# Reordering the roundings of the second norm, the issue of the accumulator's first values, and the splitting of expert weights in a one-core vision block with mixture of experts

## The chip, the cores and the metric

The kernel runs on one core of a Trainium2 chip. The metric is the device time in microseconds of one execution; lower is better. The engines are TensorE (PE, matrix products), VectorE (DVE), ScalarE (ACT), GpSimd (POOL) and SyncE (SP), which only issues transfers.

## The reference, cut to what matters

32 images are cut into 36 patches each, which makes 1152 tokens of width 256: nine tiles of 128. The second half of the block is what the change is in.

```python
h = patches @ W_proj.T + b_proj + pos_emb                  # 1152 x 256
h = h + attention(layernorm(h))                            # 16 heads, polynomial scores
x = layernorm(h)
scores = softmax(x @ gate_w.T)                             # 8 experts
topk_w, topk_i = top_k(scores, 2)
comb = zeros((T, 8)).at[arange(T)[:, None], topk_i].add(topk_w)
y = 0
for e in range(8):                                         # hidden width 704
    y = y + comb[:, e:e+1] * ((silu(x @ w1[e]) * (x @ w3[e])) @ w2[e])
out = h + y + (silu(x @ sw1) * (x @ sw3)) @ sw2            # shared expert, hidden width 384
```

## The kernel before

All engines run one hand-written program each, in order; they meet at named counters (semaphores). `act.wait_ge(s("y_add"), n)` holds ScalarE until the counter y_add has reached n. What stands behind a waiting instruction in the same engine's program waits too. A transfer belongs to the queue of the engine that issues it.

**Second norm (about 97 to 117 us).** For each tile T of nine VectorE adds the attention's output (line 595), takes the statistics (599, 603), ScalarE makes the deviation (`std_dev`, 464), VectorE its reciprocal (607) and applies the norm (611), which writes xh2 tile T and counts xh2_s. TensorE transposes the tile and makes the router's logits. ScalarE copies the transposed tile (`x2_ev`, 515). For the experts the tile is also kept as two 16-bit numbers: ScalarE rounds it (`x2_high`, 519, counts x2_hi) and GpSimd subtracts the rounded value (420), which leaves the rest; GpSimd then writes both to a table of tokens in memory (422). ScalarE's order is x2_ev(T-1), std_dev(T+1), x2_high(T-1). GpSimd waits, besides for x2_hi, for the next tile's xh2_s.

**Routing (117 to 137 us).** A chain of small VectorE operations chooses two experts for each token and sorts the tokens into 25 blocks of 128, each with one expert. Block b's expert is at most b.

**Shared expert (137 to 160 us).** TensorE works on the nine tiles; VectorE adds the result to the residual (`y_add`, 817). After y_add of tile T the tile goes to the output in memory as the accumulator's first value (`acc_init`, 542); in the kernel before ScalarE issues it.

**Expert blocks (160 to 322 us).** For block b: GpSimd gathers 128 rows (425), SyncE turns them (`turn_x`, 304, counts x_t), TensorE makes the two hidden products in two halves (`up`, lines 895 to 897, three passes each for the 16-bit pairs; counts bg0, bg1), ScalarE applies Silu (559), VectorE multiplies (848), ScalarE rounds (566), VectorE makes the rest (861, 863), SyncE turns the result (`turn_hid`, 323), TensorE makes the output product (`down`), VectorE weights and evicts it (`y_ev`, 856, two buffers), and GpSimd scatters it with addition into the output (444); the first scatter waits until all nine first values have landed. TensorE's order is up(b), down(b-2). GpSimd gathers four blocks ahead: gather(b+4) waits until block b's rows have been turned. SyncE's order for block b is turn_x(b+2), turn_hid(b), then the loads of LOADS_AT[b].

**Expert weights.** Each expert's weights are six chunks: 0 and 1 are w1, 2 and 3 w3, 4 and 5 w2. A chunk is loaded in 32 bits into one of 16 stages (`load_chunk`, 246; a load waits until the chunk that was in this stage before has been split), rounded by ScalarE (`chunk_hi`, 256) and its rest made by VectorE (`chunk_lo`, 262, counts w_lo). 10 of the 48 chunks are split during the attention and 18 beside the shared expert; the other 20 are split in the blocks' slots as IN_BLOCK says: the first chunk of a block's slot directly behind VectorE's product of that block (and on ScalarE ahead of its Silu), the others behind the rest and the eviction. up(b), for b below 8, waits for all six chunks of expert b.

Of the kernel before, what the change touches and what calls it, by code (L numbers as in the profile page):

```python
# [23 lines left out]
TILES = TOK // P  # L24
# [6 lines left out]
E, HID, SHID = 8, 704, 384  # L31
# [13 lines left out]
CHUNKS = E * 6  # L45
IN_ATTENTION = 10
IN_SHARED = (0, 0, 2, 3, 3, 3, 3, 2, 2)
IN_BLOCK = (3, 3, 3, 3, 3, 3, 2)
STAGES = 16
HP = PD // 2  # L50
STAGE_OF = ((0, 1, 2) * 3 + (0,) + (3, 4, 5, 6, 7, 0, 1, 2) + (11, 12, 13, 14, 15) + (3, 4, 5, 6, 7, 0, 1, 2)
            + (11, 12, 13, 14, 15) + 2 * (8, 9, 10, 0, 1, 2))
LOADS_AT = ((39, 40, 41), (), (42,), (43, 44, 45), (46, 47))
AHEAD = 4


# [6 lines left out]
def vit_moe(nc, x, w_proj, b_proj, pos_rows, w_att, gate_t, w1, w2, w3, sw1, sw2, sw3, out):  # L63

    ctx = ExitStack()
    with ctx:
        def sb(name, shape, dt=F32):
            return ctx.enter_context(nc.sbuf_tensor(name, shape, dt))
# [6 lines left out]
        acc = out  # L75
# [28 lines left out]
        hres = sb("hres", [P, TILES, D])  # L104
# [82 lines left out]
        def s(name):  # L187
            if name not in S:
                S[name] = sem(name)
            return S[name]  # L190
# [78 lines left out]
        def beside_block(b):  # L269
            first = CHUNKS - sum(IN_BLOCK[b:])  # L270
            return range(first, first + IN_BLOCK[b])
        assert IN_ATTENTION + sum(IN_SHARED) + sum(IN_BLOCK) == CHUNKS

        def tokens(T):
            return slice(T * P, (T + 1) * P)
# [63 lines left out]
        def _(pool):  # L339
# [75 lines left out]
            pool.dma_start(x2d[TOK:TOK + P, :], xh2[:, 0, :].bitcast(F16)).then_inc(s("zero_done"), 16)  # L415

            for T in range(TILES):
                pool.wait_ge(s("xh2_s"), min(T + 2, TILES))
                pool.wait_ge(s("x2_hi"), T + 1)
                nc.gpsimd.tensor_tensor(xhl[:, T, 1], xh2[:, T, :], xhl[:, T, 0], ALU.subtract).then_inc(s("x2_lo"), 1)  # L420
                pool.wait_ge(s("x2_lo"), T + 1)
                pool.dma_start(x2d[tokens(T), :], xhl[:, T].rearrange("p h d -> p (h d)")).then_inc(s("x2_out"), 16)
# [8 lines left out]
            for b in range(AHEAD):  # L431
                gather(b)

            for b in range(BLOCKS + 2):
                if b + AHEAD < BLOCKS:
                    pool.wait_ge(s(f"x_t{b % 2}"), 16 * (b // 2) + 16)
                    gather(b + AHEAD)
                if b >= 2:
                    if b == 2:
                        pool.wait_ge(s("acc_init"), 16 * TILES)  # L440
                    else:
                        pool.wait_ge(s("acc_add"), 16 * (b - 2))
                    pool.wait_ge(s("by_ev"), b - 1)
                    pool.indirect_dma_start(acc, bass.IndirectOffsetOnAxis(row_of[:, b - 2:b - 1], 0),  # L444
                                            ysb[:, b % 2, :], None, compute_op=ALU.add).then_inc(s("acc_add"), 16)

        @block.scalar
        def _(act):
# [64 lines left out]
            def x2_ev(T):  # L513
                act.wait_ge(s("x2_tr"), T + 1)
                nc.scalar.activation(x2T[:, T].rearrange("p c q -> p (c q)"), bank[4 + T % 2][:, 0:D], ACT.Copy,
                                     scale=1 / XS).then_inc(s("x2_f"), 1)
            def x2_high(T):
                act.wait_ge(s("xh2_s"), T + 1)
                nc.scalar.activation(xhl[:, T, 0], xh2[:, T, :], ACT.Copy).then_inc(s("x2_hi"), 1)  # L519
            std_dev(0, "2", XS ** -2, eps_x[:, :])  # L520
            o_evict(GROUPS - 1)
            for T in range(TILES + 1):
                if T:
                    x2_ev(T - 1)
                if T + 1 < TILES:
                    std_dev(T + 1, "2", XS ** -2, eps_x[:, :])
                if T:
                    x2_high(T - 1)
            act.wait_ge(s("rt"), 2)
            nc.scalar.activation(ex, ldiff, ACT.Exp).then_inc(s("ex_s"), 1)  # L530

# [4 lines left out]
                    act.wait_ge(s("g_mul"), T)  # L536
                nc.scalar.activation(gate[:, 0:SHID], bank[UP[T % 2]][:, 0:SHID], ACT.Silu).then_inc(s("g_act"), 1)

            def acc_init(T):

                act.wait_ge(s("y_add"), T + 1)
                act.dma_start(acc[tokens(T), :], hres[:, T, :]).then_inc(s("acc_init"), 16)

            g_act(0)
            for T in range(TILES):
                if T + 1 < TILES:
                    g_act(T + 1)
                for i in beside_tile(T):
                    chunk_hi(act, i)
                if T >= 2:  # L550
                    acc_init(T - 2)
            acc_init(TILES - 2)
            acc_init(TILES - 1)
            chunk_hi(act, beside_block(0)[0])

            def silu(b):
# [11 lines left out]
            for b in range(BLOCKS - 1):  # L568
                silu(b)
                h_hi(b)  # L570
                if b < E - 1:
                    for i in beside_block(b)[1:]:
                        chunk_hi(act, i)
                if b + 1 < E - 1:
                    chunk_hi(act, beside_block(b + 1)[0])
            silu(LAST)
            act.wait_ge(s("by_mm"), LAST - 2)
# [8 lines left out]
        def _(dve):  # L586
# [277 lines left out]
                                       ALU.mult, ALU.subtract).then_inc(s("bh_lo"), 1)  # L864
            for b in range(BLOCKS - 1):
                mul(b)
                if b < E - 1:
                    chunk_lo(dve, beside_block(b)[0])
                h_lo(b)
                if b >= 2:  # L870
                    y_ev(b - 2)
                if b < E - 1:
                    for i in beside_block(b)[1:]:
                        chunk_lo(dve, i)
            y_ev(LAST - 2)
# [13 lines left out]
        def _(pe):  # L889
# [217 lines left out]
            def expert_of(b):  # L1107
                return pe.value_load(blk[0:1, b:b + 1], min_val=0, max_val=E - 1)

            def up(b):  # L1110
                e = expert_of(b)
                if b < E:
                    pe.wait_ge(s("w_lo"), 6 * b + 6)
                pe.wait_ge(s(f"x_t{b % 2}"), 16 * (b // 2) + 16)
                for i in range(2):
                    if b:
                        pe.wait_ge(s(f"bm{i}"), b)
                    for j, base in enumerate((W1, W3)):
                        for k in range(DC):
                            o = base + k * HID + i * HALF  # L1120
                            ins = passes(bank[2 * i + j][:, 0:HALF], lambda h: xT[:, b % 2, DC * h + k, :],
                                         expert_at(e, 0, o, HALF), expert_at(e, 1, o, HALF), k == 0, k == DC - 1)
                    ins.then_inc(s(f"bg{i}"), 1)

            def down(b):
                e = expert_of(b)
                if b >= 2:
                    pe.wait_ge(s("by_ev"), b - 1)
                pe.wait_ge(s(f"h_t{b % 3}"), 16 * (b // 3) + 16)
                psum, turned = bank[6 + b % 2][:, 0:D], hlT[:, b % 3]  # L1130
                for k in range(HC - 1):
                    o = W2 + k * D
                    passes(psum, lambda h: turned[:, HC * h + k, :], expert_at(e, 0, o, D), expert_at(e, 1, o, D),
                           k == 0, False)
                o = W2 + (HC - 1) * D
                t.matmul(psum, turned[0:HLAST, HC - 1, :], expert_at(e, 1, o, D)[0:HLAST], start=False, stop=False)  # L1136
                t.matmul(psum, turned[:, HC - 1, :], expert_at(e, 0, o, D), start=False, stop=True).then_inc(s("by_mm"), 1)  # L1137
# [75 lines left out]
```

## Time and profile before

| | us |
|---|---|
| median of 3 runs | 323.0 (322.34 to 324.05) |
| profiled execution | 324.55 |
| its span | 322.8 |
| PE, DVE, ACT, POOL busy in the span | 281.2, 198.7, 137.9, 95.8 |

The span is the time between the first and the last instruction of the profiled execution; the rest of its time lies around it. Busy times count an engine's own instructions; waits, branches and the issue of transfers are not in them. The chain that ended last goes through TensorE for 66% of the span, through VectorE for 15%.

### The profile page before, as it was taken

What the parts mean: (1) busy time and instruction counts of PE and PEld (TensorE: products, weight loads), DVE (VectorE), ACT (ScalarE), POOL (GpSimd) and SP (SyncE); (2) the same over time, 40 slices, a digit from 0 to 9 for tenths busy, and PEclk for the clock granted to TensorE, in tenths of its full rate; (3) what the DMA queues carried; (4) which work ended last, traced back from release to release, by engine and by line L of the source; (5) the groups of instructions that cost most, each with busy time, mean ns of one, the idle gap of its engine ahead of it and who ended that gap; (6) DMA issues with size and microseconds to landing.
All of it is one profiled execution on the core that took longest, in us unless ns stands there. A gap on an engine that the chain in (4) does not pass through costs nothing.

```text
span 322.8 us, 7147 instructions
## 1 busy us (share of the span) xinstructions
PE 281.2 (87%) x2462; PEld 214.7 (67%) x2462; DVE 198.7 (62%) x439; ACT 137.9 (43%) x274; POOL 95.8 (30%) x156
## 2 busy tenths in 40 slices
PE   3979979999978786799977998699999999999970
PEld 1668868777766686699844665466767666676750
DVE  0287768898867858988878777344344434434430
ACT  0114279888823360056767555232322233232210
POOL 3790000000001560052101453434435354432331
PEclk9999999999979997999999999799999999999995
DMA  6990002325007421099999899766879788785631
GB/s 192 402 368 35 2 15 85 95 84 191 11 2 239 154 82 51 0 319 302 358 298 230 174 238 228 126 109 127 136 126 125 150 141 142 126 136 95 105 36 24
DMA packets 70050, 47.28 MB, mean 146 GB/s; under 512 B 50817, under 2 KB 62977, under 8 KB 69889
## 3 DMA queue, kind: packets, MB, share of 16 engines
q1 hardware_dynamic: 62672, 35.79, 44.8%
q0 software_dynamic: 5328, 8.00, 14.0%
q10 hardware_dynamic: 2016, 3.02, 2.7%
q8 instruction: 23, 0.38, 0.5%
q14 instruction: 11, 0.08, 0.1%
HBM read 28.98 MB, written 5.90 MB: 108 GB/s over the span
## 4 chain that ended last, share of the span: by engine, by line
PE 66%; DVE 15%; ACT 6%; DMA 6%; issue 3%; SPq 1%; POOLq 1%; ACTq 0%; DVEq 0%
PE bank L895 13%; PE bank L896 13%; PE bank L897 13%; PE bank L909 6%; PE bank L1039 4%; PE bank L970 3%; PE bank L1087 3%; PE bank L955 2%; PE bank L979 2%; DMA fw<-xh 2%; DMA experts<-in_w_proj 2%; DMA stage<-in_L_ffn_w 2%; DVE xh L611 1%; PE bank L1137 1%; PE bank L1136 1%
## 5 line engine op out<-in xcount | busy, mean ns | idle before, releaser
L895 PE MATMUL bank<-experts,fw 128*128 x200 | 63.1, 316 | 7.7 <-DVE experts L262 3.5
L444 POOL DMA_INDIRECT out<-fw,row_of x25 | 40.8, 1632 | 81.1 <-DVE fw L856 64.9
L897 PE MATMUL bank<-experts,fw 128*128 (+1 forms) x201 | 63.3, 315 | 0.0
L896 PE MATMUL bank<-experts,fw 128*128 x200 | 63.1, 315 | 0.0
L848 DVE SCALAR_TENSOR_TENSOR fw<-bank,fw 128x352 f32<-128x352 f32 x50 | 26.0, 524 | 54.4 <-ACT fw L559 54.4
L559 ACT ACTIVATE fw<-bank 128x352 f32<-128x352 f32 x50 | 22.9, 462 | 70.9 <-PE bank L897 70.8
L425 POOL DMA_INDIRECT xh<-x2d,row_of x25 | 26.6, 1064 | 49.0 <-DMA fw<-xh 23.3
L895 PE MATMUL bank<-experts,xa 128*128 x126 | 34.4, 273 | 1.7 <-DVE xa L879 1.7
L896 PE MATMUL bank<-experts,xa 128*128 x126 | 34.3, 273 | 0.0
L897 PE MATMUL bank<-experts,xa 128*128 x125 | 34.1, 273 | 0.0
L909 PE MATMUL bank<-experts 128*128 128x256 f32 x108 | 28.5, 417 | 5.6 <-DMA experts<-in_w_proj 5.6
L895 PEld LDWEIGHTS bank<-experts,fw 128*128 128x128 f16 x200 | 19.7, 99 | 18.4 <-issue 9.1
L420 POOL TENSOR_TENSOR experts<-xh,experts 128x256 f16<-128x256 f32 x9 | 6.1, 676 | 81.4 <-ACT experts L519 81.4
L909 PEld LDWEIGHTS bank<-experts 128*128 128x128 f32 x108 | 21.7, 209 | 10.0 <-issue 4.3
L1039 PE MATMUL bank<-xa,shared_w 128*128 128x128 f32 x216 | 27.5, 285 | 0.0
L1039 PEld LDWEIGHTS bank<-xa,shared_w 128*128 128x128 f32 x216 | 27.0, 201 | 0.5
L897 PEld LDWEIGHTS bank<-experts,fw 128*128 128x128 f16 (+1 forms) x201 | 19.8, 99 | 10.2
L896 PEld LDWEIGHTS bank<-experts,fw 128*128 128x128 f16 x200 | 19.7, 99 | 10.0 <-issue 0.2
L566 ACT ACTIVATE ob<-fw 128x704 f16<-128x704 f32 x24 | 19.0, 790 | 15.7 <-DVE fw L848 10.5
L652 DVE SCALAR_TENSOR_TENSOR experts<-experts,amask 108x432 f32<-108x432 f32 x44 | 24.4, 601 | 0.2
L491 ACT ACTIVATE experts<-bank,one 108x432 f32<-108x432 f32 x44 | 23.7, 626 | 0.5 <-PE bank L955 0.4
L863 DVE SCALAR_TENSOR_TENSOR ob<-fw,ob 128x640 f16<-128x640 f32 x24 | 19.6, 818 | 0.0
(180 smaller groups left out, 521.1 us busy)
## 6 DMA issues: line engine op xcount, KB each, us to landing
experts<-in_L_ffn_w SPq DMA_DIRECT2D x14, 352.0 KB, 4.9
stage<-in_L_ffn_w SPq DMA_DIRECT2D x9, 352.0 KB, 4.2
experts<-in_patches SPq DMA_DIRECT2D x7, 384.0 KB, 8.7
shared_w<-in_L_ffn_w SPq DMA_DIRECT2D x6, 352.0 KB, 5.4
stage<-in_L_ffn_w SPq DMA_DIRECT2D x5, 384.0 KB, 5.5
shared_w<-in_L_ffn_sw SPq DMA_DIRECT2D x3, 384.0 KB, 4.8
experts<-in_L_ffn_w SPq DMA_DIRECT2D x3, 384.0 KB, 6.2
x2d<-experts POOLq DMA_DIRECT2D x9, 128.0 KB, 2.0
```

The source lines that it names most:

```text
L425: pool.indirect_dma_start(xblk[:, b % AHEAD, :], None, x2d, bass.IndirectOffsetOnAxis(row_of[:, b:b + 1], 0)).then_inc(s(f"x_in{b % AHEAD} ...
L444: pool.indirect_dma_start(acc, bass.IndirectOffsetOnAxis(row_of[:, b - 2:b - 1], 0), ysb[:, b % 2, :], None, compute_op=ALU.add).then_inc( ...
L491: nc.scalar.activation(probs[0:GT, a, 4 * r:4 * r + 4, :], bank[2 + r][0:GT, 0:4 * GT].rearrange("p (h q) -> p h q", h=4), ACT.Square, bia ...
L559: nc.scalar.activation(gate[:, i * HALF:(i + 1) * HALF], bank[2 * i][:, 0:HALF], ACT.Silu, scale=1 / (XS * WS)).then_inc(s(f"ba{i}"), 1)
L652: v.scalar_tensor_tensor(pr, pr, 1.0, amask[0:GT, :].unsqueeze(1).to_broadcast([GT, 4, GT]), ALU.add, ALU.mult).then_inc(s("a_rdy"), 1)
L848: v.scalar_tensor_tensor(hid[:, i * HALF:(i + 1) * HALF], bank[2 * i + 1][:, 0:HALF], 1 / (XS * WS), gate[:, i * HALF:(i + 1) * HALF], ALU ...
L863: v.scalar_tensor_tensor(hl[:, b % 2, HID + HLAST:HL], hid[:, 0:HFULL], HS, hl[:, b % 2, 0:HFULL], ALU.mult, ALU.subtract).then_inc(s("bh_ ...
L895: t.matmul(psum, stat(0), lo, start=first, stop=False)
L896: t.matmul(psum, stat(0), hi, start=False, stop=False)
L897: return t.matmul(psum, stat(1), hi, start=False, stop=last)
L909: ins = t.matmul(bank[4 + T % 2][:, 0:D], px[:, T, k * P:(k + 1) * P], wproj_in[:, k * D:(k + 1) * D], start=k == 0, stop=k == PDC - 1)
L1039: ins = t.matmul(bank[UP[T % 2] + i][:, m * P:(m + 1) * P], shared_w[:, o:o + P], x2T[:, T, k, :], start=k == 0, stop=k == DC - 1)
```

## The change

Four edits. First, in the second norm ScalarE rounds tile T before it makes the deviation of tile T+1, where it rounded tile T-1 after it; GpSimd no longer waits for the next tile's xh2_s. Second, GpSimd issues the accumulator's first values, three after gather 3 and six in its block 2, ahead of gather 6 and the first scatter. Third, up waits for four of the expert's six chunks (w1 and w3), and down waits for all six. Fourth, the 20 chunks are split in nine blocks and not in seven, and LOADS_AT is shifted to match.

```diff
-IN_BLOCK = (3, 3, 3, 3, 3, 3, 2)
+IN_BLOCK = (2, 2, 3, 3, 3, 3, 2, 1, 1)
...
-LOADS_AT = ((39, 40, 41), (), (42,), (43, 44, 45), (46, 47))
+LOADS_AT = ((39, 40), (41,), (), (42, 43, 44), (45, 46, 47))
...
             for T in range(TILES):
-                pool.wait_ge(s("xh2_s"), min(T + 2, TILES))
                 pool.wait_ge(s("x2_hi"), T + 1)
...
             for b in range(AHEAD):
                 gather(b)
 
+            def acc_init(T):
+                pool.wait_ge(s("y_add"), T + 1)
+                pool.dma_start(acc[tokens(T), :], hres[:, T, :]).then_inc(s("acc_init"), 16)
+            for T in range(3):
+                acc_init(T)
             for b in range(BLOCKS + 2):
+                if b == 2:
+                    for T in range(3, TILES):
+                        acc_init(T)
                 if b + AHEAD < BLOCKS:
                     pool.wait_ge(s(f"x_t{b % 2}"), 16 * (b // 2) + 16)
                     gather(b + AHEAD)
...
             for T in range(TILES + 1):
                 if T:
                     x2_ev(T - 1)
+                if T < TILES:
+                    x2_high(T)
                 if T + 1 < TILES:
                     std_dev(T + 1, "2", XS ** -2, eps_x[:, :])
-                if T:
-                    x2_high(T - 1)
...
-            def acc_init(T):
-
-                act.wait_ge(s("y_add"), T + 1)
-                act.dma_start(acc[tokens(T), :], hres[:, T, :]).then_inc(s("acc_init"), 16)
...
-                if T >= 2:
-                    acc_init(T - 2)
-            acc_init(TILES - 2)
-            acc_init(TILES - 1)
...
                 silu(b)
                 h_hi(b)
-                if b < E - 1:
+                if b < len(IN_BLOCK):
                     for i in beside_block(b)[1:]:
                         chunk_hi(act, i)
-                if b + 1 < E - 1:
+                if b + 1 < len(IN_BLOCK):
                     chunk_hi(act, beside_block(b + 1)[0])
...
                 mul(b)
-                if b < E - 1:
+                if b < len(IN_BLOCK):
                     chunk_lo(dve, beside_block(b)[0])
                 h_lo(b)
                 if b >= 2:
                     y_ev(b - 2)
-                if b < E - 1:
+                if b < len(IN_BLOCK):
                     for i in beside_block(b)[1:]:
                         chunk_lo(dve, i)
...
                 if b < E:
-                    pe.wait_ge(s("w_lo"), 6 * b + 6)
+                    pe.wait_ge(s("w_lo"), 6 * b + 4)
...
             def down(b):
                 e = expert_of(b)
+                if b < E:
+                    pe.wait_ge(s("w_lo"), 6 * b + 6)
```

## Rows read from the trace of the kernel before

**Rows 1.** Busy time by stretch; after PEclk (granted clock): DMA share, GB/s.

```profile
80.00:100.00 20.00, 17.21 (x241) 13.21 (x240) 14.96 (x39) 11.23 (x25) 0.00 (x0) 0.91 0.11 36
...
200.00:210.00 10.00, 6.47 (x37) 3.90 (x36) 4.62 (x9) 2.88 (x6) 5.05 (x4) 0.83 0.76 138
```

**Rows 2.** TensorE's waits, 160 to 215 us: total, times, longest.

```profile
PE bank L895 <- DVE experts L262: 3.5, 1, 3.5
PE bank L895 <- DMA fw<-xh: 1.6, 1, 1.6
PE bank L895 <- DVE fw L848: 1.3, 1, 1.3
PE bank L895 <- issue: 1.2, 1, 1.2
```

**Rows 3.** Timeline around the second norm: start, duration, engine, line.

```profile
102.42 0.83 DVE L611 TENSOR_SCALAR xh<-hres,mv,rstd 128x256 f32<-128x256 f32 x1
102.44 0.67 POOL L420 TENSOR_TENSOR experts<-xh,experts 128x256 f16<-128x256 f32 x1 [77.56 <-ACT experts L519]
...
103.84 0.29 ACT L464 ACTIVATE std<-mv,eps_x 128x1 f32<-128x1 f32 x1 [1.28 <-DVE mv L603]
104.04 0.40 ACT L519 ACTIVATE experts<-xh 128x256 f16<-128x256 f32 x1
...
104.57 0.83 DVE L611 TENSOR_SCALAR xh<-hres,mv,rstd 128x256 f32<-128x256 f32 x1
...
115.11 0.41 DVE L611 TENSOR_SCALAR xh<-hres,mv,rstd 128x256 f32<-128x256 f32 x1
```

**Rows 4.** Timeline at 16 to 20 us, first norm.

```profile
16.13 3.62 POOL L377 TENSOR_TENSOR hres<-hres,ob 128x768 f32<-128x768 f32 x2
...
16.98 1.11 DVE L611 TENSOR_SCALAR ob<-hres,mv,rstd 128x256 f32<-128x256 f32 x1
...
18.53 0.42 DVE L595 SCALAR_TENSOR_TENSOR hres<-bank,hres 128x256 f32<-128x256 f32 x1
```

**Rows 5.** Timeline, after the last tile.

```profile
116.85 1.28 ACT L530 ACT_TABLE_LOAD   x1
```

**Rows 6.** Timeline of ScalarE, start of the expert blocks.

```profile
160.90 2.27 ACTq L542 DMA_DIRECT2D out<-hres  x2
...
163.97 0.80 ACT L559 ACTIVATE fw<-bank 128x352 f32<-128x352 f32 x2
```

**Rows 7.** The chain that ended last, 160 to 212 us: start, duration.

```profile
163.94 6.58 DMA fw<-xh
...
183.58 0.32 PE bank L895
...
187.37 0.47 ACT fw L559
...
198.88 0.84 ACT experts L256
...
204.36 0.47 PE bank L895
204.83 0.29 PE bank L896
```

**Rows 8.** Timeline of SyncE's queue; then all turnings of gathered rows (line 304).

```profile
172.65 1.23 SPq L304 DMA_TRANSPOSE fw<-xh  x1
...
197.01 1.24 SPq L304 DMA_TRANSPOSE fw<-xh  x1
...
DMA to landing us min/median/max: 2.5/3.9/6.6
```

**Rows 9.** Timeline of VectorE in block 4.

```profile
190.58 0.95 DVE L262 SCALAR_TENSOR_TENSOR experts<-xh,experts 128x768 f16<-128x768 f32 x1
```

**Rows 10.** DMA issues by line, KB each, median landing; first scatter in GpSimd's timeline.

```profile
x2d<-experts POOLq DMA_DIRECT2D x9, 128.0 KB, 2.0
...
178.65 2.33 POOL L444 DMA_INDIRECT out<-fw,row_of  x1 [6.86 <-DVE fw L856]
```

## The prediction

> **What bounds the kernel now.** I read the busy table by stretch first [rows 1]. In the expert blocks, from 160 us on, what stands out is 200 to 210: TensorE busy for 6.5 of 10 us, and a mean granted clock of 0.83, so a piece of it ran at 1.2 GHz and not at 2.4. The list of TensorE's waits from 160 to 215 us gives the stalls exactly [rows 2]: four, of 1.3, 1.6, 1.2 and 3.5 us. After them the list holds only one, in the last block. From about 97 to 117 us the timeline shows another regime: a chain over the nine tiles that goes through VectorE, with TensorE following. Its period is the distance of two applications of the norm (line 611), 104.57 - 102.42 = 2.15 us [rows 3]. Between the regimes lie the routing arithmetic (a VectorE chain) and the shared expert (TensorE without a wait); the change touches neither, so both only slide.
>
> Times below are of the trace before. Everything after the second norm slides by what that norm gains, so I cost the expert blocks at their old times and add the two gains.
>
> **Rounding ahead of the next deviation, and the dropped wait.** In the trace ScalarE computes the next deviation at 103.84 and only then rounds the older tile at 104.04, because in its queue the rounding stands behind a deviation that is not ready. GpSimd's subtraction (line 420) comes 0.15 us after the rounding, that is together with the next line 611: 102.44 against 102.42. That line 611 then takes 0.83 us and not 0.41 as the last one does (115.11), and ends 0.14 after the subtraction [rows 3]. Six of nine tiles show this. The early rows say the same more strongly: line 611 took 1.11 and ended with GpSimd's line 377, while line 595, which reads PSUM, kept its 0.42 inside it [rows 4].
>
> After the change the rounding of tile T follows as soon as line 611 of tile T ends; call that moment a. Rounding from a+0.04 to a+0.44; subtraction from a+0.59 to a+1.26 (0.67 long). The deviation of the next tile is ready at a+0.59 as now, so it isn't held. The next line 611 starts at a+1.32 (103.25 to 104.57), 0.06 after the subtraction, and by the ends above a subtraction that ran 0.3 longer would still cost nothing. So each of six loses 0.42 to 0.43: 2.6 us, period 1.72. TensorE's own work in a period is about 1.6 (transposes, projection or shared products, logits), less than 1.72 but not by much. The dropped wait is implied by the rounding's own count, so it costs or gives nothing more. After the last tile ScalarE loads the table for Exp at 116.85 [rows 5]; now one rounding fewer stands before it. That is 0 to 0.4 us, the length of a rounding; I take 0.2. Sum of the norm: **2.8 us**. Below: 0 if the two still meet. Above: 3.0.
>
> The Trainium skill, "SBUF — State Buffer", the section on engine ports, says that the pair of ports shared by VectorE and GpSimd is an exclusive lock held for the whole instruction, and that descriptors which GpSimd writes wait for it too. By that rule line 422's issue (a+1.56 to a+2.11) would be held by line 611 until a+1.72, and GpSimd's cycle of 1.56 would become 1.72, exactly the new period. No overlap of the two is in this trace; what follows if GpSimd slips is the first rival.
>
> **Accumulator's first values from GpSimd's queue.** ScalarE's queue had nine of these. The last two hold it: it issues them from 160.90 to 163.17, then does one split, then both Silu halves of block 0 at 163.97 [rows 6], although the first half's products were ready near 162.1 (up of block 0 ends at 163.94 and takes 3.8, half of it for each). After the change the first Silu runs at 162.1, VectorE's product follows at 162.75 behind its last addition, and up of block 1 starts when up of block 0 ends, at 163.94 and not 165.23. That stall of 1.3 is gone. But it buys nothing: SyncE issues the turning of block 2's rows when up of block 0 has ended, at 163.94, and it lands 6.58 later [rows 7]. Block 2's up stays at 170.73, and TensorE waits for it in one piece from about 167.65: **3.1 us idle where there were 1.3 and 1.6**. Gain 0.
>
> On GpSimd the first three writes stand after gathers 0 to 3 and before gather 4; its next gather waits until a turning lands, so they fit. The six others stand behind gather 5, and gather 6 is released only at 170.5. So gathers don't move. The same nine writes of 128 KB move; only their issuer changes.
>
> **Fewer splits in the first blocks.** Blocks 0 and 1 now split 2 and 2 chunks, not 3 and 3. SyncE's queue was held at loads whose stage had to be split first: it turned block 3's rows only at 172.65, 3.5 us after up of block 1 ended, and block 3's up began 5.1 later [rows 8], after the stall of 1.2. Now only loads 39 and 40 stand there, and their stages are split by 167.6; load 41 comes a block later. The turning goes out near 169.1 and lands between 171.6 and 175.7 (by 2.5 to 6.6, the lowest and highest landing). Block 2's up and down 0 end at 176.5, so the stall goes: **gain 1.2**.
>
> **Up waits for four of six chunks.** Up of block 7 asked for 48 splits, now for 46. In the new table block 6 splits chunks 44 and 45, so 46 is again reached with the second split of block 6, one place in VectorE's order after the product, the split, the rounding rest and the eviction. The wait isn't removed; what changes is what is ahead of it. Now chunk 46's load lands at 198.86 and ScalarE's split stands before its Silu, which costs about 1 us; chunk 44 will be loaded some 5 us earlier. In block 4, where nothing was late, the last Silu began at 187.37 and the second split ran from 190.58 for 0.95: 4.15 us from the end of up to the end of that split [rows 9]. From block 4's up (183.58) to the stall (204.36 - 3.5) are three ups and three downs, 17.3 us, 5.75 a block, of it 3.8 for up (183.58 to 187.37). With 1.2 gained, down 4 ends at 199.65 and up 6 two us before it, at 197.6; the 46th split is done at 201.75, so block 7's up starts near **201.9, not 204.36: 2.5 us** including the 1.2. The stall is 2.2 and not 3.5.
>
> SyncE's queue is the cover here. Load 44 now waits for block 4's first split (about 188.0), ahead of the turning for block 6, which goes out at 188.4 (188.57 before); load 47 waits for block 5's first split (193.8), ahead of the turning for block 7, which went out at 197.01 [rows 8] and will again. With the median landing of 3.9 that is 200.9, before 201.75; with 6.6 it is 203.6 and takes back 1.8. The new wait before down (6b+6) has nothing to wait for: down 7 comes after up 9, with the 48th split in block 8; TensorE alone stands behind it.
>
> **The clock.** Behind the 3.5 us stall the matmuls went 0.29 apart and not 0.15 [rows 7]; nine of them, with 0.47 for the first and not 0.32: 1.3 us lost. Stalls of 1.2 to 1.6 had no such follower [rows 2]. It did fall once from 80 to 100 us with TensorE busy for 17.2 of 20, so shorter gaps are no guarantee [rows 1]. A stall of 3.1 is nearer to 3.5 than to 1.6: I charge 1.3 at block 2. A stall of 2.2 is nearer to 1.6: I give 1.3 back at block 7. Both are open, 0 or 1.3 each.
>
> **Sum.** 2.8 + 2.5 + 1.3 - 1.3 = 5.3 us. The profiled execution took 324.55 us (span 322.8 and 1.75 around it), so 319.2; the median of the shown runs is 323.0, 1.55 under the profiled one, and I apply the same offset: **317.7 us**. I take anything within 0.5% (1.6 us) as what a measurement can't tell from no change.
>
> **Rivals.**
> First, GpSimd slips and its subtraction still meets line 611. For it: only 0.06 us between them on paper. Against: 0.3 of slack in the ends, and the last tile's subtraction hurts nobody. The norm gives 0.2: 320.3 us.
> Second, SyncE's turnings for blocks 6 or 7 are late, because two waiting loads now stand ahead of them. Landings of 6.6 give back 1.8: 319.5; with the clock falling there too, 320.8.
> Third, the clock alone: it holds at both stalls, 316.4; it falls at both, 319.0.
> Fourth, slower: the first values issued by GpSimd land late and the first scatter, which waits for all nine, with them. It starts at 178.65, and the last write can be issued near 163; the same form (line 422) landed in 2.0 [rows 10]. It begins to cost past 178.65, reaches TensorE through the two eviction buffers some 5 us later, and the kernel ends slower than before only if that write takes over 26 us: 324 us or more. Writes would have to land 13 times more slowly than those do.
>
> **Chances.** Forecast with its clock variants 0.75 (317.7 itself 0.35, 319.0 0.2, 316.4 0.2); first rival 0.07; second 0.1; fourth 0.03; losses in sum that leave within 0.5%, 0.05. Eight in ten lie from 315.9 to 320.5; the likeliest case's own is 316.9 to 318.5. Faster by over 0.5%: 0.91; within: 0.06; slower: 0.03.
>
> **What would show it.** Line 611 at 0.41 in all nine tiles and a period of 1.72; no TensorE wait before block 1, one of 3 us on the turned rows before block 2, none before block 3, one near 2.2 us before block 7, still put down to line 262; granted clock of 200 to 210 nearer 1. Wrong if line 611 stays at 0.83, if block 7 waits for the turned rows, or if block 2's rows land at another time than 6.6 us after issue.

## The result, and the profile after

| | before | after |
|---|---|---|
| median (five runs each, side by side) | 323.0 (322.34 to 324.05) | 320.7 (318.0 to 321.08) |
| ratio after / before, 95% interval | | 0.990 (0.987 to 0.993) |
| profiled execution; its span | 324.55; 322.8 | 318.0; 316.3 |
| all runs of this study | 323.0 (80 runs, 319.35 to 327.57) | 319.0 (19 runs, 313.57 to 324.25) |

The ratios leave out executions more than about 1.5% above the fastest one of the same kernel, while the medians are of all. The change makes the kernel faster: by 2.3 us between the medians of the first comparison (3.3 by its ratio), by 4.0 between the medians over all runs, where 5.3 were forecast. The first median, 320.7, lies 0.2 us above the forecast's range, the median of all 19 runs inside it. The executions of the changed kernel differ by more than the parts of the change are worth, and much of this study is about where they differ.

In the kernel after, lines 611, 420, 464, 519, 262 are 609, 419, 471, 526, 262, and the first pass of up is line 893. First the timeline of the second norm after (start, duration, engine, line), which answers to [rows 3]:

```profile
103.17 0.67 POOL L419 TENSOR_TENSOR experts<-xh,experts 128x256 f16<-128x256 f32 x1 [0.21 <-ACT experts L526]
...
103.95 0.40 DVE L609 TENSOR_SCALAR xh<-hres,mv,rstd 128x256 f32<-128x256 f32 x1
104.14 0.56 POOL L421 DMA_DIRECT2D x2d<-experts  x1 [0.30 <-POOL experts L419]
...
104.39 0.42 ACT L526 ACTIVATE experts<-xh 128x256 f16<-128x256 f32 x1 [0.60 <-DVE xh L609]
...
104.89 0.67 POOL L419 TENSOR_TENSOR experts<-xh,experts 128x256 f16<-128x256 f32 x1 [0.20 <-ACT experts L526]
104.94 0.29 ACT L471 ACTIVATE std<-mv,eps_x 128x1 f32<-128x1 f32 x1
...
105.67 0.41 DVE L609 TENSOR_SCALAR xh<-hres,mv,rstd 128x256 f32<-128x256 f32 x1
```

The order is now: norm at 103.95, rounding at 104.39, subtraction from 104.89 to 105.56, next norm at 105.67. The two no longer meet, the norm takes 0.41 and not 0.83, and the period is 1.72 and not 2.15.

TensorE's waits from 160 to 215 us after (total, times, longest), for [rows 2]:

```profile
PE bank L893 <- DVE experts L262: 2.2, 1, 2.2
PE bank L893 <- DMA fw<-xh: 1.3, 1, 1.3
```

Four waits of 7.6 us have become two of 3.5. The one before block 7, on line 262, is 2.2 as forecast. The one before block 2, on the turned rows, is 1.3 where 3.1 was forecast. The chain that ended last, after (start, duration), for [rows 7], and SyncE's turnings of gathered rows, for [rows 8], show when the rows left and landed:

```profile
162.61 4.60 DMA fw<-xh
167.21 0.20 issue
167.42 0.32 PE bank L893
...
197.09 0.89 DVE experts L262
198.12 0.32 PE bank L893
```

```profile
162.61 1.21 SPq L304 DMA_TRANSPOSE fw<-xh  x1
...
168.63 1.21 SPq L304 DMA_TRANSPOSE fw<-xh  x1
...
192.39 1.22 SPq L304 DMA_TRANSPOSE fw<-xh  x1
```

Block 2's rows landed 4.60 after issue and not 6.58. Block 3's turning, the second row, went out at 168.63 and block 3 waited for nothing. Block 7's, the third, went out at 192.39, 4.6 us earlier than before. ScalarE's timeline at the start of the expert blocks (for [rows 6]) has the first Silu at 160.82, while up of block 0 still runs, and the second at 162.61, as soon as that up has ended:

```profile
160.82 0.47 ACT L557 ACTIVATE fw<-bank 128x352 f32<-128x352 f32 x1 [0.59 <-PE bank L895]
162.61 0.46 ACT L557 ACTIVATE fw<-bank 128x352 f32<-128x352 f32 x1 [1.32 <-PE bank L895]
```

The busy time by stretch, for [rows 1] (the number behind the busy times is the granted clock):

```profile
80.00:100.00 20.00, 17.11 (x239) 13.02 (x237) 14.85 (x38) 11.35 (x26) 1.22 (x2) 0.91 0.11 37
200.00:210.00 10.00, 10.00 (x75) 7.03 (x74) 5.69 (x11) 4.17 (x7) 4.87 (x4) 1.00 0.88 138
135.00:140.00 5.00, 5.00 (x28) 4.62 (x27) 3.02 (x6) 1.46 (x2) 3.36 (x3) 0.66 0.98 314
```

The stretch from 200 to 210 is repaired. The last row is a stretch that the prediction never looked at: at the start of the shared expert the granted clock falls to its lower level (a mean of 0.66 over these 5 us). TensorE's rows there, before and then after:

```profile
135.79 0.69 PE L1094 MATMUL bank<-experts 128*128 128x125 bf16 x9 [1.32 <-DVE experts L788]
137.46 1.56 PE L1087 MATMUL bank<-shared_w,fw 128*128 128x256 f32 x6 [0.98 <-DVE fw L812]
```

```profile
134.46 2.47 PE L1085 MATMUL bank<-shared_w,fw 128*128 128x256 f32 x6 [0.99 <-DVE fw L810]
```

The same six products take 2.47 us and not 1.56, behind nearly the same gap (0.98 and 0.99). From the routing's last result, `row_of` (137.97 before, 134.97 after), to the end of up of block 0 took 25.97 us before and 27.64 after.

Where the 6.5 us between the two profiled executions lie, in order of time:

| stretch | before | after | difference | forecast |
|---|---|---|---|---|
| start to line 611 of the second norm's first tile | 97.36 | 97.17 | -0.2 | 0 |
| the nine tiles, first to last | 17.75 | 15.18 | -2.6 | -2.6 |
| last norm to `row_of` | 22.86 | 22.62 | -0.2 | -0.2 |
| `row_of` to end of up 0 | 25.97 | 27.64 | +1.7 | 0 |
| end of up 0 to start of up 7 | 40.42 | 35.51 | -4.9 | -1.2 |
| up 7 itself | 5.1 | 3.8 | -1.3 | -1.3 |
| the rest | 113.4 | 114.4 | +1.0 | 0 |

The last row was not traced further: from the end of up 7 to the end of up 24 it holds 98.1 and 98.3 us, the rest of the 1.0 lies behind up 24.

### The profile page after: what moved, and what is told of

Same layout as the page of the kernel before. It is cut to its first block, busy times and chain, and to the rows that moved or that the text cites. A ratio compares the mean times of both kernels' runs of the same rounds, so it can differ in the third digit from the quotient of the medians.

```text
span 316.3 us, 7140 instructions
## 1 busy us (share of the span) xinstructions
PE 280.8 (89%) x2462; PEld 215.7 (68%) x2462; DVE 196.0 (62%) x439; ACT 138.9 (44%) x274; POOL 103.0 (33%) x165
## 4 chain that ended last, share of the span: by engine, by line
PE 74%; DVE 12%; ACT 5%; DMA 4%; issue 3%; POOLq 1%; SPq 0%; ACTq 0%; DVEq 0%
PE bank L893 15%; PE bank L895 14%; PE bank L894 14%; PE bank L907 6%; PE bank L1037 5%; PE bank L1085 3%; PE bank L968 3%; PE bank L953 2%; DMA experts<-in_patches 2%; PE bank L977 2%; PE bank L1013 2%; PE bank L1137 2%; PE bank L1136 2%; DMA fw<-xh 1%; ACT experts L498 1%
## 5 line engine op out<-in xcount | busy, mean ns | idle before, releaser
L424 POOL DMA_INDIRECT xh<-x2d,row_of x25 | 28.9, 1157 | 38.6 <-DVE row_of L796 21.2
L1037 PE MATMUL bank<-xa,shared_w 128*128 128x128 f32 x216 | 27.5, 285 | 0.0
```

The lines of the kernel that those rows point to most:

```text
L424: pool.indirect_dma_start(xblk[:, b % AHEAD, :], None, x2d, bass.IndirectOffsetOnAxis(row_of[:, b:b + 1], 0)).then_inc(s(f"x_in{b % AHEAD} ...
L1037: ins = t.matmul(bank[UP[T % 2] + i][:, m * P:(m + 1) * P], shared_w[:, o:o + P], x2T[:, T, k, :], start=k == 0, stop=k == DC - 1)
```

## The experiments

Each ratio is against the kernel before, with 95% intervals; the medians are of this kernel and of the kernel before, run side by side. "Row_of to up 0" and "up 0 to up 7" are the stretches of the table above, the second to the end of up 7 (45.5 before, 39.3 after); each is one profiled execution.

**The three parts alone.** e1_norm is before with the second norm's edits only, e2_first with the accumulator's first values only, e3_split with the tables and the waits only, and e4_again is the changed kernel once more.

e1_norm:

```diff
-                pool.wait_ge(s("xh2_s"), min(T + 2, TILES))
...
+                if T < TILES:
+                    x2_high(T)
                 if T + 1 < TILES:
                     std_dev(T + 1, "2", XS ** -2, eps_x[:, :])
-                if T:
-                    x2_high(T - 1)
```

e2_first:

```diff
+            for T in range(3):
+                acc_init(T)
...
+                if b == 2:
+                    for T in range(3, TILES):
+                        acc_init(T)
```

e3_split:

```diff
-IN_BLOCK = (3, 3, 3, 3, 3, 3, 2)
+IN_BLOCK = (2, 2, 3, 3, 3, 3, 2, 1, 1)
...
-                    pe.wait_ge(s("w_lo"), 6 * b + 6)
+                    pe.wait_ge(s("w_lo"), 6 * b + 4)
```

> The second norm's edit alone (rounding ahead of the next deviation, and the wait for the next tile's xh2_s dropped). Theory A, the parts add: 323.0 - 2.8 = 320.2, line 611 at 0.41 everywhere, the expert blocks with the same four stalls (1.3, 1.6, 1.2, 3.5). Theory B, the change's shortfall sits in this part, because a norm that ends sooner moves TensorE's gaps in the routing so that the clock falls at the start of the shared expert (1.7 us lost there in the changed kernel's profile): 321.5 to 322.

> Only the issue of the accumulator's first values moved to GpSimd. Theory A: 323.0, up of block 1 starts without a stall and block 2 waits about 3 us for its turned rows instead. Theory B, the two writes of ScalarE at 161 to 163 us were what made block 2's turned rows land 6.6 us after issue (4.6 in the changed kernel): block 2 starts up to 2.0 earlier, 321.

> Only the tables of splits and loads and the waits of up and down. Theory A: 323.0 - 1.2 (block 3) - 1.3 (block 7's stall shorter) = 320.5, and 1.3 more where the clock holds behind the shorter stall: 319.2. Theory B, the loads only shift and another transfer is late: within 1 us of 323.0.

> The changed kernel once more, for its median and a second profile. Its profiled execution took 318.0, the other four 320.4 to 321.1. Theory A, the clock's falls differ between executions: a second profile near 320.7 shows the same waits, but slow matmuls in another place or in one place more. Theory B, a transfer is late in most executions: the same slow stretches, and a longer wait of TensorE at block 2 or block 7.

| | ratio | medians | row_of to up 0 | up 0 to up 7 |
|---|---|---|---|---|
| e1_norm | 0.994 (0.990 to 0.997) | 321.1 / 323.15 | 27.95 | 41.6 |
| e2_first | 0.996 (0.992 to 1.000) | 322.9 / 323.15 | 25.98 | 45.4 |
| e3_split | 0.997 (0.994 to 1.001) | 323.05 / 323.15 | 27.6 | 42.3 |
| e4_again | 0.982 (0.976 to 0.988) | 318.7 / 323.15 | 27.5 | 41.3 |

The second norm alone has the whole of its 2.57 us in the trace (15.17 from first to last), and 2.05 in the median; neither other part can be told from nothing. The medians of the three parts add up to -2.4 us, and e4_again has -4.4. By the ratios the parts add up to 1.3%, and the changed kernel has 1.0, 1.8 and 1.0% in its three comparisons, so nothing here shows that the parts help each other.

e1_norm's trace doesn't have the four stalls of before, though its blocks are those of before. TensorE waits 1.0, 0.6, 1.2 and, before block 7, 2.3 us:

```profile
PE bank L894 <- DVE experts L262: 2.3, 1, 2.3
```

In the kernel before, ScalarE had stood for 2.46 us in front of its split at 198.88, until a chunk's load landed 5.76 us after its issue; e2_first shows the same (2.50), with a wait of 3.6 before block 7. In e1_norm ScalarE doesn't wait there. So the step from 3.5 to 2.2 before block 7 also comes without the new table and the new waits, when that load lands in time. The median, 321.1, lies between the two theories, and theory B's fall of the clock is in the trace (27.95).

The trace of e3_split (TensorE's waits, then the busy time of a stretch) shows the wait for line 262 still at 2.2 us, and the clock at its lower level behind it:

```profile
PE bank L895 <- DVE experts L262: 2.2, 1, 2.2
```

```profile
201.00:205.50 4.50, 4.43 (x19) 2.48 (x20) 0.53 (x1) 0.46 (x1) 2.57 (x2) 0.62 0.90 160
```

In e4_again, which is the changed kernel instruction by instruction, it fell there too, and did not in the profile after:

```profile
197.00:202.00 5.00, 5.00 (x23) 2.85 (x24) 0.52 (x1) 0.46 (x1) 3.19 (x3) 0.66 0.86 140
```

From the end of up 6 to the end of up 7 it was 9.7 us in e4_again and 8.0 after: 1.7 us between two executions of one program, behind the same stall of 2.2.

**Which part of the third edit works.** e5_waits is before with only the waits changed and the old tables; e6_old_table is the changed kernel with the old tables; e7_table is the changed kernel with another division of the 20 chunks, which puts the 46th split into block 5.

e5_waits (on the kernel before):

```diff
-                    pe.wait_ge(s("w_lo"), 6 * b + 6)
+                    pe.wait_ge(s("w_lo"), 6 * b + 4)
...
+                if b < E:
+                    pe.wait_ge(s("w_lo"), 6 * b + 6)
```

e6_old_table (on the changed kernel):

```diff
-IN_BLOCK = (2, 2, 3, 3, 3, 3, 2, 1, 1)
+IN_BLOCK = (3, 3, 3, 3, 3, 3, 2)
-LOADS_AT = ((39, 40), (41,), (), (42, 43, 44), (45, 46, 47))
+LOADS_AT = ((39, 40, 41), (), (42,), (43, 44, 45), (46, 47))
```

e7_table (on the changed kernel):

```diff
-IN_BLOCK = (2, 2, 3, 3, 3, 3, 2, 1, 1)
+IN_BLOCK = (2, 3, 3, 3, 3, 4, 1, 1)
```

> The kernel before with the new waits of up and down alone, the old tables kept. In the old table the 46th split is the last of block 5 and no longer the second of block 6. Theory A (the wait does it, and the new table gives it back): no wait for line 262 before block 7, so 3.5 us and the 1.3 of slow matmuls behind them are gone, less what the late Silu of block 6 still holds: 318.5 to 320.5, faster than the table and the waits together (323.05 in the run before, 0.997). Theory B (the stall at block 7 is set by the order of products, splits and eviction in block 6, whichever count is asked for): 2 us or more of stall stay, 321.5 to 323.

> The changed kernel with the old tables of splits and loads. Theory A: as in the run above, no stall of 2.2 before block 7, but block 3 waits 1 us for its turned rows again: 1 to 2.5 us faster than the changed kernel, 316.5 to 318.5. Theory B: 1.2 us slower than the changed kernel (block 3's stall), about 321.

> The changed kernel with the 20 splits as (2, 3, 3, 3, 3, 4, 1, 1), so that the 46th is done in block 5, and no load waits for the next block's first split. Theory A: block 3 and block 7 both without a stall, 2.2 us and, where the clock fell behind it, 1.3 more: 316 to 317.5. Theory B, four splits in block 5 hold block 6's product, or the turned rows of block 7 are late: no gain, 319.5.

| | ratio | medians | wait for line 262 before block 7 | row_of to up 0 | up 0 to up 7 |
|---|---|---|---|---|---|
| e5_waits | 0.997 (0.994 to 1.000) | 320.7 / 323.0 | none | 25.97 | 40.7 |
| e6_old_table | 0.985 (0.980 to 0.989) | 318.1 / 323.0 | none | 27.6 | 39.2 |
| e7_table | 0.985 (0.979 to 0.990) | 317.5 / 323.0 | none | 25.98 | 42.4 |

Where the 46th split lies in block 5 and up asks for 46, no wait for line 262 is left before block 7. With the old tables (e5_waits, e6_old_table) nothing else holds block 7 either. The new table moves the 46th split to block 6 and keeps a wait of 2.2 us, so two parts of the same edit work against each other there. In e7_table another wait of nearly that length stands in the same place, for block 7's turned rows, as theory B had it:

```profile
192.63 5.47 DMA fw<-xh
```

```profile
198.31 0.32 PE L893 MATMUL bank<-experts,fw 128*128 x1 [1.91 <-DMA fw<-xh]
```

The first row is of the chain that ended last, the second of TensorE's timeline. In that chain this turning stands behind three weight loads, and the first of these behind a split of VectorE. e10_best, below, has the same table and the same wait, of 2.4 us. So this table trades one wait for another: 7.7 us from up 6 to up 7, where the changed kernel has 8.0 and e5_waits and e6_old_table 5.8 and 5.9.

In the medians none of this is resolved: e5_waits is 2.3 us under the kernel before and yet the interval of its ratio reaches 1; e6_old_table (318.1) and e7_table (317.5) are the lowest, but the changed kernel has 318.7 and 318.65 beside other runs, and the intervals of the ratios overlap. In e6_old_table six of the periods after block 7 are 5.9 to 6.2 and not 5.65, which up to up 24 costs 2 us (100.2 for 98.3). The cause of that was not found; it isn't the old table alone, as e5_waits has the same table and 98.1.

e7_table's trace also holds the one long wait that the prediction had described for block 2. Its chain, TensorE's waits from 160 to 170, and the stretch behind them:

```profile
159.70 6.42 DMA fw<-xh
166.12 0.21 issue
```

```profile
PE bank L893 <- DMA fw<-xh: 3.1, 1, 3.1
```

```profile
167.00:170.50 3.50, 3.50 (x14) 1.85 (x13) 1.25 (x2) 0.63 (x2) 0.79 (x1) 0.51 1.11 278
```

The rows landed 6.42 after issue, TensorE stood for 3.1 and the clock fell behind it; from the end of up 1 to the end of up 2 it was 8.5 us where the profile after has 5.0. e2_first also has one gap there, 2.8, with the clock low from 168.7 to 172.1. The profile puts that gap down to line 262, but up of block 2 asks for 18 splits and 28 were done before the blocks, so the turned rows are what is left. So the mechanism exists; what differs is when the turned rows land. From issue to landing it was 3.4 (e3_split), 3.6 (e11_act), 4.1 (e4_again), 4.6 (after), 4.8 (e12_again), 5.6 (e10_best), 6.3 (e5_waits), 6.4 (e7_table) and 6.6 (before).

**Is block 2's landing late because of the loads ahead of it?** In SyncE's queue three loads stand ahead of the turning. e8_turn_first moves them behind it.

```diff
-            for i in range(36, 39):
-                load_chunk(sp, i)
             for b in range(BLOCKS - 1):
                 if b + 2 < BLOCKS:
                     turn_x(b + 2)
+                if b == 0:
+                    for i in range(36, 39):
+                        load_chunk(sp, i)
```

> The changed kernel with three weight loads (36 to 38) put behind the turning of block 2's rows in SyncE's queue. Theory A, the landing of 4.6 to 6.6 us is the queue's backlog of loads: it falls to 2.5 to 3.5, and block 2 starts 1 to 2 us earlier; its stall of 1.3 goes. 318 to 319. Theory B, the landing is set by the transfers issued before 157 us and not by these three: no change in the landing, 319.5 to 320.

Measured: 321.4 / 323.0, ratio 0.994 (0.991 to 0.998), less of a gain than the changed kernel's 0.982 to 0.990 in its three comparisons. Up 1 to up 2 took 4.7, near the changed kernel's 4.7 to 5.2; the wait of 0.9 in it is for VectorE's product (line 847). But now the transfers behind the three loads were late. SyncE's rows, then TensorE's wait in the timeline and the stretch behind it (line 323 turns a block's hidden rows, `xa`):

```profile
163.24 2.11 SPq L304 DMA_TRANSPOSE fw<-xh  x1
165.41 1.51 SPq L246 DMA_DIRECT2D shared_w<-in_L_ffn_w  x3
166.96 2.10 SPq L323 DMA_TRANSPOSE xa<-ob  x1
169.11 2.07 SPq L246 DMA_DIRECT2D stage<-in_L_ffn_w  x2
171.29 1.21 SPq L304 DMA_TRANSPOSE fw<-xh  x1
```

```profile
173.57 0.33 PE L894 MATMUL bank<-experts,xa 128*128 x1 [2.12 <-DVE experts L262]
```

```profile
173.50:177.00 3.50, 3.42 (x16) 2.18 (x16) 0.96 (x2) 2.74 (x4) 0.00 (x0) 0.52 1.27 262
```

The stall of 2.1 is ahead of down of block 0, which reads `xa`, and not ahead of an up. The profile puts it down to line 262, but that down asks for six splits, long done, so what is left is the turning of block 0's hidden rows. It went out 3.8 us after the end of up 0, where the profile after has 2.9. The clock falls behind that stall: 9.6 us for up 2 to up 3 and not 5.7. Block 3's turning went out at 171.29 and not at 168.63, and its rows landed at 176.43, 0.8 before up 3 began; without the first stall this would have been the next one. Block 2's rows were there 4.4 us after issue, inside the 3.4 to 6.6 seen with the loads ahead of it, so this execution doesn't show the loads to be what makes them late. What makes them late is open.

**Does the clock at the shared expert cost what the trace says?** e9_fill puts unread products of TensorE into its gaps in the routing, at the shared expert and before up 7, to keep it at work. Nothing reads them and they write to a bank's unused columns; the outputs are the kernel's own. e10_best has the table of e7_table and the fillers of the routing and the shared expert.

```diff
             pe.wait_ge(s("consts"), 1)
+            for _ in range(30):
+                t.matmul(bank[7][:, 384:496], ones[:, :], tri[:, 0:112], start=True, stop=True)
             pe.wait_ge(s("sel_s"), 1)
...
+            def fill(n, b):
+                for _ in range(n):
+                    t.matmul(bank[b][:, 384:496], ones[:, :], tri[:, 0:112], start=True, stop=True)
             def s_down(T):
+                if T in (0, 2):
+                    fill(20 if T == 0 else 14, 7)
                 pe.wait_ge(s("g_mul"), T + 1)
...
                 for j in range(2 * TILES):
+                    if j == TILES:
+                        fill(20, 7)
...
+                if b == 7:
+                    fill(30, 5)
```

> The changed kernel with small matmuls, whose results nobody reads, in TensorE's gaps: 30 ahead of the wait for the choice of experts, 20 ahead of the first shared down, 20 and 14 around the second half of the slot table, 30 ahead of block 7's up. The waits stay, the gaps are filled. Theory A, the falls of the clock behind these gaps cost time: no slow matmuls in the shared expert or at block 7, 1.3 to 3 us faster than the changed kernel of the same call. Theory B, the clock's falls lie beside the chain in most executions: within 0.7 us of it.

> The changed kernel with the table (2, 3, 3, 3, 3, 4, 1, 1) and the small matmuls in the routing's gaps. Theory A: both gains add, 3 to 4.5 us faster than the changed kernel. Theory B: only the table counts, 1 to 2 us.

The clock at the start of the shared expert held in both; these are e9_fill's busy time and timeline there, with the first six products at 1.56 and not 2.47:

```profile
133.00:138.00 5.00, 4.70 (x35) 4.44 (x34) 3.85 (x10) 2.32 (x4) 2.66 (x2) 1.00 0.87 265
```

```profile
133.35 1.56 PE L1092 MATMUL bank<-shared_w,fw 128*128 128x256 f32 x6 [0.30 <-DVE fw L810]
```

From `row_of` to up 0 it was 25.97 and 25.98 again, as before the change, so the 1.65 us are the clock's in these traces. The filler before up 7 left the chain there as it was: 8.0 us from up 6 to up 7. The medians didn't follow: 319.1 / 323.0, ratio 0.991 (0.987 to 0.994) for e9_fill and 319.65 / 323.0, 0.989 (0.984 to 0.994) for e10_best, where the changed kernel beside them had 318.65. e9_fill's stretches are 25.97 and 40.7, e10_best's 25.98 and 44.2 (gaps in the first blocks of both, up 2 to up 3 at 9.4 in e10_best). The 1.65 us isn't found in the median, and e10_best, which joins both edits, is no better: theory A of neither run came true.

**The first values alone, in the changed kernel.** e11_act is the changed kernel with ScalarE issuing them as before; e12_again is the changed kernel a third time.

```diff
-            for T in range(3):
-                acc_init(T)
...
+            def acc_init(T):
+
+                act.wait_ge(s("y_add"), T + 1)
+                act.dma_start(acc[tokens(T), :], hres[:, T, :]).then_inc(s("acc_init"), 16)
```

> The changed kernel with the accumulator's first values issued by ScalarE again. Theory A, the prediction's: block 1 waits 1.3 us again, block 2 starts at the same time, no difference to the changed kernel (within 0.5 us). Theory B, block 2's turned rows land before TensorE wants them in most executions: 1 us or more slower.

> The changed kernel a third time, as the one to compare the three others with: between 318.7 and 320.7, the two medians so far.

e11_act has 320.5 / 323.0, ratio 0.993 (0.989 to 0.997); e12_again 318.65 / 323.0, 0.990 (0.984 to 0.995). The edit's stall is there in e11_act: TensorE waits 1.1 us before block 1 for VectorE's product (line 847), and up 0 to up 1 takes 4.8 where the profile after, e4_again and e12_again all have 3.6. Before block 2 TensorE doesn't wait at all in e11_act; it waits 1.3 in after, 1.5 in e12_again and 0.9 in e4_again. These are all of its waits from 160 to 215 us in e11_act:

```profile
PE bank L894 <- DVE experts L262: 2.2, 1, 2.2
PE bank L894 <- DVE fw L847: 1.1, 1, 1.1
PE bank L894 <- DMA fw<-xh: 1.0, 1, 1.0
```

The last one stands before block 3, at 173.14. Block 2's rows had landed at 165.33, 1.0 before TensorE took them. Even so the start of block 2 didn't move: it comes 4.7 us after the end of up 0 in e11_act, and 4.8, 4.5 and 5.1 in after, e4_again and e12_again. So the gain of 1.1 at block 1 goes into a wait before block 2, as forecast, but not always into the one forecast. Where the rows land early, as in e4_again (4.1 us, 165.20), TensorE waits for VectorE's product of block 1 (line 846). Whether the 1.9 us between the two medians is the edit's isn't resolved; alone (e2_first) it had 0.2.

## Why the prediction was right or wrong

**The second norm: right.** 2.57 of 2.6 us in the nine tiles, 0.24 of 0.2 behind them, in all profiles with the edit the same to 0.01 (15.17 or 15.18) and in all without it 17.75 or 17.76. The first rival (the two still meet) is dead: the slack of 0.06 us on paper was 0.11 (105.56 to 105.67). The period is 1.72 us, as forecast. GpSimd's issue (line 421) began at 104.14, inside the norm's 103.95 to 104.35, and its 0.56 is what the same issue took before, where the two never overlapped (0.55 to 0.56). In e12_again two such issues that overlap a norm by 0.2 landed after 2.0 us, as the last two did, which hardly meet one or don't. By the rule of the Trainium skill, "SBUF — State Buffer", the section "SBUF: two separate sides", descriptors written by GpSimd wait while VectorE holds the shared ports, and the issue would have been held until 104.35. These rows show no such hold, and the measurement decides.

**"Both only slide": the step that failed.** The shared expert did not slide: behind the same two gaps as before (1.3 and 0.98 us) the clock fell to its lower level in the profile after; it fell there in seven of the twelve experiments' profiles too, and the stretch `row_of` to up 0 was 27.5 to 28.6 us there and 25.97 to 25.98 in all the others. I had taken the shared expert as TensorE without a wait and costed no clock. These traces lose 1.5 to 2.6 us there; that the medians lose it isn't shown, as e9_fill held the clock and was no faster. Of the eight profiles with the norm's edit and no fillers seven lost it (not e7_table), of the four without it only e3_split, of two with fillers none; with so few executions, chance isn't excluded.

**First values: right in the gain, wrong in the size of the wait.** No wait before block 1, as forecast, and the gain went into one wait before block 2. But that was 1.3 us and not 3.1, because the landing of 6.58 was a value of one execution, taken as fixed; 3.4 to 6.6 were measured. The prediction had named this itself as a sign that it would be wrong, and it came. That is 1.98 of the 3.7 us by which the blocks up to up 7's start beat the forecast; 1.3 is the clock, which I charged at block 2 and which held in all three profiles of the changed kernel; 0.4 is left, and may be the periods (5.65 us and not 5.75). Where the landing is late, as in e7_table, it is as forecast, the fall of the clock with it. Where it is early, the prediction left out the wait for VectorE's product that takes its place.

**Block 3: right in the profile after, not in all.** No wait in after and e12_again, and up 2 to up 3 went from 7.0 to 5.7, 1.3 against 1.2. But e4_again waits 0.5 there for the turned rows, and e3_split and e11_act, which have the same tables, 0.9 and 1.0. The forecast had the rows land at 175.7 at the latest and TensorE free at 176.5. What it missed is that block 2 can start earlier: with its rows there after 3.4 to 4.1 us, block 3's are wanted sooner.

**Block 7: right in the wait, not shown to be the edit's, open in the clock.** 2.2 us forecast, 2.2 measured in the profile after, e4_again and e12_again. But e1_norm has 2.3 with the old tables and waits: the 3.5 of before held a late load, which the prediction saw and counted as a part of the kernel. The clock held in two of these and fell in e4_again; over the eight profiles with a wait of 2.2 to 2.4 there it held in five. I gave 1.3 back as the likelier, and it is 1.7 when it happens. The reason for the stall also held: e5_waits, e6_old_table and e7_table, with the 46th split in block 5, have no wait for line 262. The second rival, late turnings, didn't come in the changed kernel, but it is real: in e7_table and e10_best block 7 waits 1.9 and 2.4 for its turned rows. In the profile after block 7's turning went out at 192.39, where I had left it at 197.01 for want of a chain, which makes the forecast too careful. The fourth, slower, didn't either: 175.32 for the first scatter, no TensorE wait for an eviction.

**The sum.** By the profiled executions, 6.5 us against 5.3; by the medians of all runs 4.0, by those of the first comparison 2.3. Of the ratio's intervals, the forecast's 1.6% lies in that of e4_again (1.2 to 2.4%) and above those of the first comparison (0.7 to 1.3%) and of e12_again (0.5 to 1.5%), so 5.3 is likely too much. The 6.5 of the profiled executions is the forecast and two errors of opposite sign (+1.7 at the shared expert, -3.7 in the blocks); that these partly cancel is luck. The medians I can't decompose: I took the kernel before at the landing of its profiled execution, and the median runs of before may have had a shorter one and a smaller gain at block 2 to give. That was not measured.

## What to carry to other kernels

A landing time from one execution is a draw from a range (here 3.4 to 6.6 us); before a sum is made with it, look at the same transfer in every execution you have. Cost a gap of TensorE at its length, and note how its successor's clock stood: a level that held is a level that may fall. When a change relaxes a wait and moves the work it waits for, look where the last unit of work now stands, and what is next in line: here the new table kept a wait of 2.2 us that the relaxed count had removed, and a third table that avoids it met a wait of 1.9 us for turned rows. A stall in one trace is not yet the kernel's: the 3.5 us before block 7 was 2.3 in another execution with the same blocks.

## What the runs showed of the hardware

Three executions of one program had spans of 316.3, 316.5 and 311.8 us. Of the 4.5 us between the first and the last, 4.2 are there when the second norm begins (97.17 and 92.94), and 2.8 when ScalarE copies out the first attention products (39.28 and 36.52). There VectorE's norm (line 609) and GpSimd meet in the first norm. The third tile's norm in the profile after (timeline, VectorE and GpSimd) comes 0.37 us behind a memset's start:

```profile
16.69 1.11 DVE L609 TENSOR_SCALAR ob<-hres,mv,rstd 128x256 f32<-128x256 f32 x1
...
19.54 2.97 POOL L410 MEMSET experts<- 32x3456 f32 x1
...
19.91 2.75 DVE L609 TENSOR_SCALAR ob<-hres,mv,rstd 128x256 f32<-128x256 f32 x1
```

In e12_again the first tile's norm had started 1.3 us earlier (13.37, 14.66), and the third tile's was ahead of the memset; the last row is the fourth tile's, which after has at 24.55:

```profile
18.88 0.82 DVE L609 TENSOR_SCALAR ob<-hres,mv,rstd 128x256 f32<-128x256 f32 x1
19.61 3.01 POOL L410 MEMSET experts<- 32x3456 f32 x1
...
21.76 1.01 DVE L609 TENSOR_SCALAR ob<-hres,mv,rstd 128x256 f32<-128x256 f32 x1
```

So 1.3 us at the start became 2.8, by who came first. The other 1.4 of the 4.2 goes with the clock. The profile after has the fall between 80 and 100 us that its first row of busy time shows (0.91), and e12_again has none (1.00). Among the twelve profiles with the late copy, six have that fall and begin the second norm at 96.8 to 97.6; the six without it begin at 95.8 to 96.1. e2_first has the order of e12_again and its copy at 36.54; in the other twelve profiles the third tile's norm stands behind the memset, takes 2.5 to 2.95 us and the copy comes at 39.3 to 39.7. This was read in the profiles and not tried by a kernel of its own. The third tile's norm took 2.75 us, where the same instruction takes 0.41 elsewhere, and ended 0.15 behind the memset's end. By the rule of the Trainium skill, "SBUF — State Buffer", the section "SBUF: two separate sides", whichever of the two starts first has the shared ports for its whole instruction. These rows agree with it; those of [rows 3] can't tell, as there the norm is stamped 0.02 us ahead of the subtraction and is the one that waits.
